# Moving three sets of M and one quarter of x in an adapter-and-expert layer on one core

## The diff under test

Batch 2's quarter 0 takes the place in W's ring that quarter 2 had. W's last part is issued before two quarters of batch 2, where it came after them. Of the second-half sets, (3, 1) is made right behind batch 3's B product (among batch 2's outputs), (0, 1) behind batch 4's, (1, 1) behind batch 5's, and (2, 1) by itself among batch 4's outputs. Before, (0, 1) and (1, 1) stood behind batches 4's and 5's B products and (3, 1) and (2, 1) by themselves. Banks and two late slots of x are renumbered to suit.

```diff
--- before.py
+++ after.py
@@ -59,11 +59,11 @@
 
 RING, A_SLOT = (X_SLOTS, X_SLOTS + 1, X_SLOTS + 2), X_SLOTS + 3
 ALL_SLOTS = X_SLOTS + 4
-FIRST_LOADS = list(zip(quarters(0, 0, 1, 2, 3) + quarters(1, 0, 1, 2, 3) + quarters(2, 0, 1), range(10)))
-NEXT_LOADS = [((2, 2), RING[0]), ((2, 3), 10), ((3, 2), 11)]
+FIRST_LOADS = list(zip(quarters(0, 0, 1, 2, 3) + quarters(1, 0, 1, 2, 3) + quarters(2, 1, 2), range(10)))
+NEXT_LOADS = [((2, 0), RING[0]), ((2, 3), 10), ((3, 2), 11)]
 LATE_LOADS = [((3, 3), (0, 0)), ((4, 0), (0, 1)), ((3, 0), RING[1]), ((3, 1), RING[2]), ((4, 1), A_SLOT), ((4, 2), (0, 2)),
-              ((4, 3), (1, 0)), ((5, 0), (0, 3)), ((5, 1), (1, 1)), ((5, 2), (1, 2)), ((5, 3), (1, 3)), ((6, 0), (2, 0)),
-              ((6, 1), (2, 1)), ((6, 2), (2, 3)), ((6, 3), (3, 2)), ((7, 0), (3, 3)), ((7, 1), (4, 0)), ((7, 2), (4, 1)),
+              ((4, 3), (1, 0)), ((5, 0), (0, 3)), ((5, 1), (1, 1)), ((5, 2), (1, 2)), ((5, 3), (1, 3)), ((6, 0), (2, 1)),
+              ((6, 1), (2, 2)), ((6, 2), (2, 3)), ((6, 3), (3, 2)), ((7, 0), (3, 3)), ((7, 1), (4, 0)), ((7, 2), (4, 1)),
               ((7, 3), (4, 2))]
 X_SLOT = {}
 X_TURN = {}
@@ -77,9 +77,9 @@
              + [(b, c) for b in range(2, BATCH) for c in range(CH)])
 OUT_BANK = ([0, 1, 2, 3, 4, 0, 1, 2, 4, 0, 1, 2]
             + [3, 4, 0, 5, 4, 5] + [0, 1, 2, 3] + [4, 5, 0, 1, 2, 3, 4, 5, 0, 1]
-            + [2, 3, 4, 5, 0, 1, 2, 3, 4, 5, 0, 1, 2, 3, 4, 5]
+            + [2, 3, 4, 5, 4, 5, 0, 1, 2, 3, 4, 5, 0, 1, 2, 3]
+            + [4, 5, 0, 4, 5, 4, 0, 1, 2, 3, 5, 4, 0, 1, 2, 3]
             + [0, 1, 4, 5, 4, 5, 4, 5, 0, 1, 2, 3, 4, 5, 0, 1]
-            + [2, 3, 4, 5, 4, 5, 4, 5, 0, 1, 2, 3, 4, 5, 0, 1]
             + [(2 + n) % 6 for n in range((BATCH - 5) * CH)])
 OUT_NUMBER = {at: n for n, at in enumerate(OUT_ORDER)}
 
@@ -88,7 +88,7 @@
 HALVES = 2
 LAST_BANKS = [OUT_BANK[BATCH * CH - 1], (OUT_BANK[BATCH * CH - 1] + 1) % 6]
 
-SETS = [(0, 0), (1, 0), (2, 0), (3, 0), (0, 1), (3, 1), (1, 1), (2, 1)]
+SETS = [(0, 0), (1, 0), (2, 0), (3, 0), (3, 1), (0, 1), (1, 1), (2, 1)]
 
 
 def half(h):
@@ -312,14 +312,14 @@
             load_x(1, 3)
             load_w(3, 1)
             load_b(2)
+            load_x(2, 1)
+            load_x(2, 2)
+            load_w(3, 2)
+            load_w(3, 3)
+
+            sp.wait_ge(w_used, (QUARTERS - 1) * QUARTERS + 1)
             load_x(2, 0)
-            load_x(2, 1)
-            load_w(3, 2)
-
-            sp.wait_ge(w_used, (QUARTERS - 1) * QUARTERS + 1)
-            load_x(2, 2)
             load_x(2, 3)
-            load_w(3, 3)
             load_b(3)
             load_x(3, 2)
 
@@ -471,12 +471,12 @@
             exp(2)
             copy_zt(2)
             copy_bx(3)
+            copy_m(3, 1)
             exp(3)
             copy_zt(3)
             copy_bx(4)
             copy_m(0, 1)
             exp(4)
-            copy_m(3, 1)
             copy_zt(4)
             copy_bx(5)
             copy_m(1, 1)
@@ -613,9 +613,9 @@
             routing(2)
             finish(0, 12, 16)
             finish(1, 6, 16)
-            finish(2, 0, 5)
+            finish(2, 0, 6)
             routing(3)
-            finish(2, 5, 16)
+            finish(2, 6, 16)
             for b in range(3, BATCH - 1):
                 first = 6 if b < 5 else 5
                 finish(b, 0, first)
@@ -784,34 +784,33 @@
             turn_z(2)
             multiply_out(1, 13, 16)
 
-            multiply_out(2, 0, 4)
-            multiply_b(3)
-            multiply_out(2, 4, 5)
-            multiply_head(3)
-            multiply_out(2, 5, 13)
-            turn_z(3)
-            multiply_out(2, 13, 16)
-
-
-            for b, one, other in ((3, 0, 3), (4, 1, 2)):
+
+            def beside(b, q):
                 multiply_out(b, 0, 3)
                 multiply_b(b + 1)
-                outputs_left(b, 1)
-                multiply_m(one, 1)
+                outputs_left(b, 1 if b == STRIPS else 2)
+                multiply_m(q, 1)
                 multiply_head(b + 1)
 
-                assert OUT_BANK[OUT_NUMBER[b, 3]] > 3
                 multiply_out(b, 3, 4)
-                if b >= STRIPS:
-                    set_copied(one, 1, 1)
+                if b == STRIPS:
+                    set_copied(q, 1, 1)
                 multiply_out(b, 4, 6)
-                set_copied(one, 1)
-                multiply_m(other, 1)
-                multiply_out(b, 6, 8)
-                multiply_out_behind(other, 1, b, 8)
-                multiply_out(b, 12, 13)
+
+            for b, q in ((2, 3), (3, 0)):
+                beside(b, q)
+                multiply_out_behind(q, 1, b, 6)
+                multiply_out(b, 10, 13)
                 turn_z(b + 1)
                 multiply_out(b, 13, 16)
+            beside(STRIPS, 1)
+            set_copied(1, 1)
+            multiply_m(2, 1)
+            multiply_out(STRIPS, 6, 8)
+            multiply_out_behind(2, 1, STRIPS, 8)
+            multiply_out(STRIPS, 12, 13)
+            turn_z(STRIPS + 1)
+            multiply_out(STRIPS, 13, 16)
             for b in range(5, BATCH - 1):
                 multiply_out(b, 0, 4)
                 multiply_b(b + 1)
```

## The program it belongs to

```python
Bx = einsum('bni,bri->bnr', x, B[ids])            # the "B product" of a batch
c = einsum('bnr,bor->bno', Bx, A[ids])
result = einsum('bnd,od->bno', c, W_base) + b_base
probs = softmax(einsum('bnd,ed->bne', c, W_gate))
top_p, top_i = top_k(probs, 2); top_p = top_p / sum(top_p)
route_w = sum(one_hot(top_i, 8) * top_p[..., None], axis=-2)
h = einsum('bnd,erd->bner', c, A_experts)
delta = einsum('bner,eor->bno', h * route_w[..., None], B_experts)
x = x + result + 2 * delta
```

## Baseline

| | |
|---|---|
| median of 3 runs | 239.81 us (239.79 to 240.19) |
| profiled execution, its own time | 239.62 us |
| its span in the trace | 238.0 us |
| PE busy | 230.1 us (97%) |
| DVE busy | 126.7 us (53%) |
| ACT busy | 35.2 us (15%) |
| DMA over the span | 371 GB/s |

### Profiler output for the unedited kernel

The page is one execution under the profiler, slowest core; times in us unless marked ns, Lnnn a source line. Parts: engine busy times, 40 slices in busy tenths (PEclk is TensorE's granted clock), DMA queues, the critical chain, the costliest instruction groups (busy, mean ns, idle before and its releaser), DMA issues.

```text
span 238.0 us, 2942 instructions
## 1 busy us (share of the span) xinstructions
PE 230.1 (97%) x1135; PEld 93.8 (39%) x1135; DVE 126.7 (53%) x244; ACT 35.2 (15%) x68; POOL 23.3 (10%) x50
## 2 busy tenths in 40 slices
PE   7999999999999999999999999899999999999993
PEld 3334753433442343234433432343344334344441
DVE  0101320202455450549965962985398479569983
ACT  2110103222200410140101103510431011011000
POOL 2101010000002000010220110011001201101000
PEclk9999999999999999999999999999999999999999
DMA  5999999999999999998799999999869995924996
GB/s 199 314 400 421 415 416 421 423 415 421 423 415 420 426 420 424 419 419 365 255 408 406 421 423 422 426 424 401 325 240 399 398 416 227 383 106 176 397 397 264
DMA packets 16576, 88.57 MB, mean 372 GB/s; under 512 B 2290, under 2 KB 5490, under 8 KB 6578
## 3 DMA queue, kind: packets, MB, share of 16 engines
q1 hardware_dynamic: 10514, 58.00, 60.4%
q0 software_dynamic: 4160, 29.62, 30.3%
q10 hardware_dynamic: 1888, 0.75, 1.2%
HBM read 54.82 MB, written 33.55 MB: 371 GB/s over the span
## 4 chain that ended last, share of the span: by engine, by line
PE 72%; DMA 20%; DVE 4%; SPq 1%; ACT 1%; issue 1%; DVEq 0%; ACTq 0%
PE out_ps L712 22%; PE g_ps L650 18%; DMA m_sb<-WT 15%; PE g_ps L712 14%; PE bx_ps L679 9%; DMA out<-m_sb 5%; PE out_ps L665 3%; PE out_ps L660 2%; PE tok_ps L727 2%; DVE x_sb L600 1%; DVE m_sb L600 1%; PE bx_ps L695 1%; ACT m_sb L436 1%; PE tok_ps L689 1%; SPq L238 1%
## 5 line engine op out<-in xcount | busy, mean ns | idle before, releaser
L712 PE MATMUL out_ps<-zt_sb,m_sb 128*128 128x512 f32 x158 | 72.9, 595 | 0.0
L650 PE MATMUL g_ps<-m_sb,a_sb 128*128 128x512 f32 x128 | 57.5, 598 | 1.2 <-DMA m_sb<-WT 0.7
L600 DVE SCALAR_TENSOR_TENSOR x_sb<-out_ps,bias_sb,x_sb 128x512 f32<-128x512 f32 x71 | 50.8, 745 | 12.7 <-PE out_ps L712 9.9
L712 PE MATMUL g_ps<-zt_sb,m_sb 128*128 128x512 f32 x96 | 47.4, 603 | 0.0
L712 PEld LDWEIGHTS out_ps<-zt_sb,m_sb 128*128 128x128 f32 x158 | 29.4, 190 | 36.9 <-issue 31.4
L650 PEld LDWEIGHTS g_ps<-m_sb,a_sb 128*128 128x128 f32 x128 | 23.5, 190 | 31.2 <-issue 28.5
L600 DVE SCALAR_TENSOR_TENSOR x_sb<-g_ps,bias_sb,x_sb 128x512 f32<-128x512 f32 x36 | 26.3, 745 | 17.7 <-PE g_ps L712 16.4
L712 PEld LDWEIGHTS g_ps<-zt_sb,m_sb 128*128 128x128 f32 x96 | 17.2, 189 | 22.5 <-issue 19.1
L679 PE MATMUL bx_ps<-x_sb,b_sb 128*32 128x512 f32 x216 | 25.4, 595 | 0.0
L386 POOL DMA_DIRECT2D out<-x_sb x24 | 12.8, 533 | 109.8 <-DVE x_sb L600 109.8
L436 ACT ACTIVATE m_sb<-out_ps 128x512 f32<-128x512 f32 x32 | 16.5, 602 | 29.4 <-PE out_ps L665 26.1
(11 more groups left out here) (66 smaller groups left out, 94.5 us busy)
## 6 DMA issues: line engine op xcount, KB each, us to landing
x_sb<-xT SPq DMA_DIRECT2D x27, 1024.0 KB, 16.0
out<-x_sb POOLq DMA_DIRECT2D x24, 1024.0 KB, 8.0
m_sb<-WT SPq DMA_DIRECT2D x16, 1024.0 KB, 11.9
m_sb<-xT SPq DMA_DIRECT2D x3, 1024.0 KB, 15.9
out<-m_sb POOLq DMA_DIRECT2D x3, 1024.0 KB, 9.8
out<-x_sb SPq DMA_DIRECT2D x5, 512.0 KB, 3.8
a_sb<-xT SPq DMA_DIRECT2D x2, 1024.0 KB, 11.3
m_sb<-EgT SPq DMA_DIRECT2D x1, 1088.0 KB, 11.3
```

What stands on the lines that cost most here:

```text
L600: dve.scalar_tensor_tensor(out=x, in0=out_bank[OUT_BANK[n]][:, :], scalar=bias_sb[:, c:c + 1], in1=x, op0=ALU.add, op1=ALU.add).then_inc(o ...
L650: mm = pe.matmul(g_ps[q % 2][:, :], a_sb[:, c, :, :].rearrange("p b r -> p (b r)"), w_ring[:, s, i, :], start=(c == 0), stop=(c == CH - 1))
L712: pe.matmul(out_bank[OUT_BANK[n]][:, :], m_sb[:, b // STRIPS, c // QC, b % STRIPS, (c % QC) * P:(c % QC + 1) * P], zt_sb[:, b % Z_SLOTS, : ...
```

## Expected

TensorE was taken as the bound, busy 230.1 of 238.0 us. Gains 0.40 + 0.88 + 0.15 = 1.43 us, less 0.1 us, gave 238.5 us, 80% between 238.0 and 239.3.

## Measured

Change in run time: -0.46%.

| | before | after |
|---|---|---|
| median, 11 runs each, taken side by side | 240.11 us | 239.11 us |
| ratio after to before, 95% interval | | 0.9954 (0.9941 to 0.9968) |
| span of the profiled execution | 238.0 us | 237.5 us |
| PE, from its first W product to the end of the last output chunk | 216.90 us | 215.87 us |

The change made the kernel 1.0 us (0.46%) faster. The span differs by less, 0.5 us, because in the profiled execution of after the first W product began 0.60 us later (16.70 us against 16.10 us), ahead of all that the change touches. The last line of the table leaves that start out, and its difference, 1.03 us, agrees with that of the medians, 1.00 us.

What follows compares the result with a forecast made beforehand.

Steps and rivals of the forecast that it cites:

- W's last part: TensorE's wait at 91.08 us: issued ahead of two 1 MB parts of x, W lands sooner, saving 0.40 us.
- Every wait in its stream moves the end one for one.: TensorE's whole stream: removing a wait shortens the run by that wait, since later batches run without any.
- The store wait: TensorE's wait at 149.60 us, before batch 3's second set: the store from W's ring lands sooner, saving 0.88 us.
- One lone set fewer: Output stretch: a set beside a B product shares most of the 0.19 us change back, saving about 0.15 us.
- The near tie: Chunk 12, batches 2 and 3: VectorE frees its bank after 5.15 us, TensorE has 5.15 us of outputs; 0.1 us subtracted.
- The slower end: Stores or VectorE late for two or three batches, TensorE waiting over 2 us anew: about 240.5 us; slower had chance 0.05.

Runs made afterwards that it cites:

- banks freed in time: Kernel after, with z's transpose one output chunk earlier in batches 2 and 3 and batch 4's first three chunks in banks 5, 4, 0: 238.91 us, ratio 0.9916.

## Review

### Why the prediction was right in its direction and near in its size

The forecast was 238.5 us from 239.8 us, a gain of 1.3 us; measured was 1.0 us (240.11 to 239.11 us), inside the range of 238.0 to 239.3 us. The main cause of the gain is that the two waits of TensorE are gone: the one for W's last part, worth 0.66 us, and the one for a store out of W's ring, worth 0.94 us. Measured is TensorE's stretch from the end of the W products near 67 us, ahead of all that was changed, to the end of the last output: 165.87 us before and 164.84 us after. The moved sets took 0.54 us of the gain back: with the second-half sets of M put back in their old places, and the rest of the change kept, that stretch was 164.30 us. The timed runs show the gain as a whole; its split rests on one trace of each kernel.

- **W's last part.** The forecast was 0.40 us, the idle time that the profile names. The two W parts took 7.53 us before and 6.87 us after: 0.66 us. The idle time counts from the drawn end of the last product, 90.68 us (87.08 + 3.60), while the next one was due at 90.52 us, eight records of 0.43 us behind 87.08, which adds 0.16 us. The first product after the wait had no weights loaded ahead, and its group took 3.70 us in place of 3.60, which adds 0.10 us.
- **"Every wait in its stream moves the end one for one."** This step failed for W's part taken alone. With only that part issued sooner, TensorE gained 0.66 us there and lost 0.36 us of it again at the store, for which it now waited 1.24 us in place of 0.88; the timed runs showed no gain (ratio 1.0004, 0.9971 to 1.0036, too wide to show 0.3 us). The gain came through only where the later wait was gone as well.
- **The store wait.** The forecast was 0.88 us; with the sets in their old places and batch 2's quarter 0 in W's ring it gave 0.94 us. The store did end in time, as forecast: after the change it was issued at 129.31 us, the two stores from the ring between 125 and 150 us took 9.7 to 10.0 us, and ScalarE began to copy the set only at 147.65 us, when TensorE had made it. But the new quarter in the ring is not needed for it: with quarter 2 in the ring again and the sets moved the stretch was as long as after the change (164.86 against 164.84 us). ScalarE then waited for the store until 148.87 us, and TensorE had three output chunks to do until past 150 us. Either the new quarter in the ring or the moved sets remove this wait; together they remove it once.
- **One lone set fewer.** The forecast was 0.15 us, since behind a set that stands by itself four records take 1.91 us where plain ones take 1.72. With the banks freed in time the moved sets gave 0.14 us over the old places (164.16 against 164.30 us).
- **The near tie.** This is the step that was mis-sized: 0.1 us was subtracted for a PSUM bank that VectorE frees just in time for chunk 12, the thirteenth output of a batch, and it cost 0.68 us. By that amount the stretch fell, to 164.16 us, when the transpose of z was put one chunk earlier and batch 4's first chunks took other banks. The forecast set the bank's release against the time when chunk 12's product was due. The weight load is due 0.43 us before that: it was due at 134.75 us and could begin only at 135.35 us, so load and product stood unhidden and 0.26 us was lost in batch 2 and 0.27 us in batch 3. A third late bank was not foreseen at all: the new bank order gives batch 4's first chunk bank 0 four chunks after batch 3's chunk 12, while VectorE still works off what heaped up during routing; the ten records from there took 4.43 us in place of 4.29. The slower end that was named as possible, VectorE late for two or three batches, thus came in kind, but at 0.68 us and not at over 2 us.

The price of the near tie stood in the trace of the kernel before. Among the outputs of batches 0 and 1 it has the same order: six outputs while VectorE routes for batch 2, then an output whose bank is freed by the first finish behind the routing. Weight loads and chain of waits there:

```profile
111.30 0.30 PEld L712 LDWEIGHTS out_ps<-zt_sb,m_sb 128*128 128x128 f32 x2 [0.84 <-DVE x_sb L600]
```

```profile
111.30 3.70 PE out_ps L712 x8
```

Eight records took 3.70 us there where eight plain ones take 3.43, 0.27 us, which is what each of batches 2 and 3 lost after the change.

The sum by what was measured, 0.66 + 0.94 + 0.14 - 0.68 = 1.06 us, is close to the 1.03 us by which TensorE's stretch fell. Its last two terms are themselves differences of that stretch; what tests the sum is that 0.66 + 0.94 = 1.60 us stand against the 1.57 us measured with the sets in their old places. That the total came out near is in part luck: W's part gave 0.26 us more than forecast and the near tie cost 0.58 us more, and the two partly cancel.

### What to carry to other kernels

Set a buffer's release against the moment when the next product's weights are due, here one record of 0.43 us ahead of the product, and not against the product; where it is late by that measure, look in the trace for a place with the same order and take the loss from there (0.27 us here), even if no wait of TensorE is listed. Two waits in one stream need not add up if the later one hangs on a transfer: remove the later one first, or both. And if two edits each remove the same wait, run each without the other; here the new quarter in the ring brought nothing beside the moved sets, and the moved sets took half a microsecond back.

### What the runs showed that was not expected

- A wait of TensorE cost more than its idle time: 0.66 us where the row says 0.40 us. A bank that was 0.16 us late by the product (135.35 us against 135.19 us) cost 0.26 us.
- Loss can hide from TensorE's rows in the list of waits. The kernel after had no wait of TensorE behind 17 us, and yet 0.68 us could be had there; it showed as an output chunk of 1.12 us among those of 0.86 us, and as a weight load that stood 0.83 us for VectorE. A loss of the same kind, 0.27 us at 111.30 us in the kernel before, stands in all six kernels; no edit here touched it.
- With W's last part alone issued sooner, the store from W's ring was issued 0.65 us sooner and ended only 0.29 us sooner, at 11.48 us in place of 11.12 us, one trace each; whether the other transfers or chance made it longer was not tried.
